# Gated attention kernel: stage 1 unrolled with a single LayerNorm, stepwise input preparation, paired rounding, later head norms and another load order

## The edit

The loop is gone: all 64 units and the drain behind them are written out, for every engine. The two LayerNorms of the input become one, with the variance term v(1+eps)+eps^2. The preparation of the next input is cut into ten pieces, put at steps of their own; XQ has two buffers, and the matmuls read the context from CTXT, not from a copy. The head norms of a unit run at the head of the step after its statistics. The five FP8 rounding passes of the attention's output work on two units at once (1,024 elements for each partition, in place in CAT, three buffers), and its output projection runs for both units of a pair at every second step, one step later than before. The weights are loaded whole into the place of WL, without waiting for stage buffers; the later batches' tokens come after the weights of group 4, their context after all weights, and ACT and DVE split the weights of groups 1 and 2 earlier.

```diff
-CONSTS = (-0.5, EPS, 0.5, 1.0 / DH, 0.25, 0.5, 1.0 / DM, 0.25)
+CONSTS = (-0.5, EPS, 0.5, 1.0 / DH, 0.25, 0.5, 1.0 / DM, 0.25,
+          0.5, (1.0 + EPS) / DM, 0.25 * (1.0 + EPS), EPS * EPS)
...
         WH = place("WH", [P, G, KD, 768], F32R)
         WL = place("WL", [P, G, KD, 768], F32R)
+        wraw = place("wraw", [P, G, KD, 768], F32, at=region1 + 4 * G * KD * 768)
...
-        stage = place("stage", [P, 3, 768], F32)
-        XQ = place("XQ", [P, 4, KD, P], F32R)
-        CT = place("CT", [P, KD, P], F32)
+        XQ = place("XQ", [P, 2, 4, KD, P], F32R)
         lnT = place("lnT", [P, KD, P], F32)
-        n12 = place("n12", [P, 2, DM], F32)
+        n2 = place("n2", [P, DM], F32)
         qy = place("qy", [P, 1024], BF16)
         qm = place("qm", [P, 1024], BF16)
-        cy = place("cy", [P, 2, 512], BF16)
-        cm = place("cm", [P, 512], BF16)
-        CAT = place("CAT", [P, 2, 4, P], BF16)
+        CAT = place("CAT", [P, 3, 2, 4, P], BF16)
+        cm = place("cm", [P, 1024], BF16)
...
-        LAG_NORM, LAG_T, LAG_S, LAG_EXP, LAG_PT, LAG_O, LAG_ROUND, LAG_F = 1, 2, 3, 4, 5, 6, 7, 8
-        def schedule(eng, step):
-            for g in range(G):
-                step(0, g, 0)
-            with eng.Fori(1, NB - 1) as b:
-                for g in range(G):
-                    step(b, g, 1)
-            for g in range(G):
-                step(NB - 1, g, 2)
-            for g in range(LAG_F):
-                step(NB, g, 3)
-        def unit(b, g, lag, kind):
-            if kind == 0 and g < lag or kind == 3 and g >= lag:
-                return None
-            ub = b if g >= lag else b - 1
-            return G * b + (g - lag), (g - lag) % G, ub
+        LAG_STATS, LAG_NORM, LAG_T, LAG_S, LAG_EXP, LAG_PT, LAG_O, LAG_ROUND, LAG_ADD, LAG_F = 1, 2, 2, 3, 4, 5, 6, 7, 8, 9
+        UNITS = NB * G
+        def schedule(step):
+            for n in range(UNITS + LAG_F):
+                step(n, lambda lag, n=n: n - lag if 0 <= n - lag < UNITS else None)
+        def pair_end(u):
+            return u if u is not None and u % 2 else None
+        FIRST_PREP = ("stats", 2), ("norm", 3), ("T", 4), ("scale0", 5), ("scale1", 5), ("clip", 6), ("and", 6), \
+            ("magic", 6), ("add", 6), ("finish0", 7), ("finish1", 7)
+        NEXT_PREP = ("stats", -4), ("norm", -3), ("T", -1), ("scale0", 0), ("scale1", 1), ("clip", 2), ("and", 3), \
+            ("magic", 4), ("add", 5), ("finish0", 6), ("finish1", 7)
+        def prep_at(n, name):
+            for c in range(1, NB):
+                if n == G * (c - 1) + dict(FIRST_PREP if c == 1 else NEXT_PREP)[name]:
+                    return c
+            return None
+        HIGH_AT = {0: 3, 1: 4, 2: 5, 3: 6, 4: 7}
+        LOW_AT = {0: 2, 1: 3, 2: 4, 3: 5, 4: 6, 5: 7}
+        TOKENS_AT = UNITS + 1
...
-            n = 0
             for g in range(G):
-                for k in range(KD):
-                    if n >= 3:
-                        sp.wait_ge(wh_done, n - 2)
-                        sp.wait_ge(wl_done, n - 2)
-                    sp.dma_start(stage[:, n % 3, 0:768], wqkv_in[:, g, k, :]).then_inc(stage_in[n % 3], 16)
-                    n += 1
+                if g == 0:
+                    for k in range(KD):
+                        sp.dma_start(wraw[:, g, k], wqkv_in[:, g, k, :]).then_inc(wraw_in[k], 16)
+                else:
+                    sp.dma_start(wraw[:, g], wqkv_in[:, g]).then_inc(wx_in[g], 16)
                 sp.dma_start(WX[:, g], wkvx_in[:, g]).then_inc(wx_in[g], 16)
-                if g == 0:
+                if g == 4:
                     sp.dma_start(X[:, 1:NB, :], x_in[1:NB].rearrange("b p d -> p b d")).then_inc(x_in_s[1], 16)
-                    sp.dma_start(CTXT[:, 1:NB], ctxT_in[:, 1:NB]).then_inc(ctx_in_s[1], 16)
+            sp.dma_start(CTXT[:, 1:NB], ctxT_in[:, 1:NB]).then_inc(ctx_in_s[1], 16)
...
+            def batch_rstd(c):
+                mean_rstd(c, lambda i, m: lsm[:, i:i + m].unsqueeze(2), lambda i, m: lst[:, i:i + m].unsqueeze(2),
+                          1, 2, ln_stats, ln_marks, eps=11)
...
             def out_scale(u, g):
-                wait(act, cat_done, u - 1)
+                q = u // 2
+                wait(act, F_done, 2 * (q - 2))
                 act.wait_ge(O_done, u + 1)
                 for j in range(4):
-                    last = nc.scalar.activation(cy[:, g % 2, P * j:P * j + P], pO[:, j], ACT.Identity,
+                    last = nc.scalar.activation(CAT[:, q % 3, u % 2, j], pO[:, j], ACT.Identity,
                                                 scale=rsm[:, 4 * g + j:4 * g + j + 1])
                 last.then_inc(co_y, 1)
...
-            for n in range(KD):
-                split_high(n)
+            split_high(0)
             act.wait_ge(first_T_done, 1)
             prep_lnT(0)
+            split_high(1)
             act.wait_ge(qaff_done, 1)
             act.wait_ge(rsm_done, 1)
-            def step(b, g, kind):
-                if kind == 0 and g + 1 < G:
+            for n in range(KD, 3 * KD):
+                split_high(n)
+            def step(n, live):
+                u = live(LAG_NORM)
+                if u is not None:
+                    normalise_last(u, u % G)
+                u = live(LAG_O)
+                if u is not None:
+                    out_scale(u, u % G)
+                u = live(LAG_EXP)
+                if u is not None:
+                    exponentials(u, u % G)
+                u = live(LAG_PT)
+                if u is not None:
+                    evacuate_probs(u, u % G)
+                u = live(0)
+                if u is not None:
+                    evacuate_projection(u, u % G)
+                u = live(LAG_T)
+                if u is not None:
+                    evacuate_queries(u, u % G)
...
             def prep_stats(c):
-                wait(dve, n1_done, c)
-                dve.wait_ge(x_in_s[0 if isinstance(c, int) and c == 0 else 1], 16)
-                nc.vector.bn_stats(lst[:, 0], X[:, c, :]).then_inc(ln_stats, 1)
-            def prep_norm1(c):
-                dve.wait_ge(ln_rstd, 2 * c + 1)
-                nc.vector.tensor_scalar(n12[:, 0], X[:, c, :], lsm[:, 0, MEAN:MEAN + 1], lsm[:, 0, RSTD:RSTD + 1], ALU.subtract, ALU.mult)\
-                    .then_inc(n1_done, 1)
-                dve.wait_ge(n1_done, c + 1)
-                nc.vector.bn_stats(lst[:, 1], n12[:, 0]).then_inc(ln_stats, 1)
-            def prep_norm2(c):
-                dve.wait_ge(ln_rstd, 2 * c + 2)
-                nc.vector.tensor_scalar(n12[:, 1], n12[:, 0], lsm[:, 1, MEAN:MEAN + 1], lsm[:, 1, RSTD:RSTD + 1], ALU.subtract, ALU.mult)\
-                    .then_inc(n2_done, 1)
+                dve.wait_ge(x_in_s[min(c, 1)], 16)
+                nc.vector.bn_stats(lst[:, :], X[:, c, :]).then_inc(ln_stats, 1)
+            def prep_norm(c):
+                dve.wait_ge(ln_rstd, c + 1)
+                wait(dve, lnT_done, c)
+                nc.vector.tensor_scalar(n2[:, :], X[:, c, :], lsm[:, MEAN:MEAN + 1], lsm[:, RSTD:RSTD + 1],
+                                        ALU.subtract, ALU.mult).then_inc(n2_done, 1)
...
-            def prep_finish(c):
-                wait(dve, P_done, G * c)
+            def prep_finish(c, h):
+                wait(dve, P_done, G * (c - 1))
                 dve.wait_ge(qi_t, c + 1)
-                nc.vector.tensor_tensor(XQ[:, :, :, :].rearrange("p t k s -> p (t k s)"), qy[:, :], qm[:, :],
-                                        ALU.subtract)
-                dve.wait_ge(ctx_in_s[0 if isinstance(c, int) and c == 0 else 1], 16)
-                nc.vector.tensor_copy(CT[:, :, :], CTXT[:, c]).then_inc(xq_done, 1)
+                cols = slice(512 * h, 512 * h + 512)
+                last = nc.vector.tensor_tensor(XQ[:, c % 2, 2 * h:2 * h + 2].rearrange("p t k s -> p (t k s)"),
+                                               qy[:, cols], qm[:, cols], ALU.subtract)
+                if h == 1:
+                    last.then_inc(xq_done, 1)
...
-            def out_finish(u, g):
-                wait(dve, F_done, u - 1)
-                dve.wait_ge(co_t, u + 1)
-                nc.vector.tensor_tensor(CAT[:, g % 2].rearrange("p j s -> p (j s)"), cy[:, g % 2], cm[:, :],
-                                        ALU.subtract).then_inc(cat_done, 1)
+            def out_round(q):
+                y = CAT[:, q % 3].rearrange("p h j s -> p (h j s)")
+                dve.wait_ge(co_y, 2 * q + 2)
+                clip(y, co_clip)
+                exponent(y, cm[:, :], co_clip, co_and, q + 1)
+                magic(cm[:, :], co_and, co_m, q + 1)
+            def out_finish(q):
+                y = CAT[:, q % 3].rearrange("p h j s -> p (h j s)")
+                add_magic(y, cm[:, :], co_m, co_t, q + 1)
+                dve.wait_ge(co_t, q + 1)
+                nc.vector.tensor_tensor(y, y, cm[:, :], ALU.subtract).then_inc(cat_done, 1)
...
             prep_stats(0)
+            prep_norm(0)
             split_low(0)
```

(216 more changed lines are left out.)

79 lines of the change are left out of this document (26 added, 53 removed).

## What the kernel has to compute

```python
def _div_clamp_fp8(x, scale):
    y = jnp.clip(x.astype(jnp.float32) / scale, -448.0, 448.0)
    y = y.astype(jnp.bfloat16).astype(jnp.float32)
    return y.astype(jnp.float8_e4m3fn).astype(jnp.float32)
def _ln(x, w, b):
    mu = jnp.mean(x, axis=-1, keepdims=True)
    var = jnp.mean(jnp.square(x - mu), axis=-1, keepdims=True)
    return (x - mu) * jax.lax.rsqrt(var + EPS) * w + b
...
ln_out = _ln(hidden_states, ln_w, ln_b)
q = _ln(fp8_linear(ln_out, wq), qln_w, qln_b)       # 16 heads of 128
k = _ln(fp8_linear(ln_out, wk), kln_w, kln_b)       # 8 groups of 128
v = fp8_linear(ln_out, wv)
core = gqa(q, k, v)                                 # softmax(q k^T / sqrt(d)) v
qx = _ln(fp8_linear(ln_out, wqx), qxln_w, qxln_b)
kx, vx = split(cond @ w_kv_x.T); kx = _ln(kx, kxln_w, kxln_b)
xout = gqa(qx, kx, vx)
catq = _div_clamp_fp8(concat(core, xout), proj_smooth)
x = x + tanh(g_xattn) * (catq @ wproj.T) * (proj_in_scale * proj_w_scale)
```

## Baseline

| | |
|---|---|
| median of three runs | 751.52 us |
| the profiled execution, own time | 749.02 us |
| its span in the profile | 747.2 us |
| PE busy | 642.8 us (86%) |
| DVE busy | 528.3 us (71%) |
| ACT busy | 495.9 us (66%) |
| POOL busy | 310.6 us (42%) |
| chain that ended last | PE 29%, DVE 28%, ACT 22%, issue 8%, POOL 8%, DMA 3% |

### One profiled run, no edit

How to read it: one execution, slowest core, us unless ns; L and a number is a source line. 1 busy time by engine, 2 the same in 40 slices (tenths; PEclk the granted TensorE clock), 3 DMA queues, 4 the chain that set the end, 5 groups by cost and what they waited for, 6 DMA issues and landing times.

```text
span 747.2 us, 14834 instructions
## 1 busy us (share of the span) xinstructions
PE 642.8 (86%) x4350; PEld 575.0 (77%) x4350; DVE 528.3 (71%) x1664; ACT 495.9 (66%) x1560; POOL 310.6 (42%) x834
## 2 busy tenths in 40 slices
PE   0878999999999999999999967689999886069996
PEld 0768898997988988979989956568777675069995
DVE  4789999999999999999999896764464574200000
ACT  4499998998998998998989986442222363012221
POOL 2645654755655646547545540760010124401112
PEclk9998999999999999999999998699999998579998
DMA  8671000000000000000000320771000291263000
GB/s 276 165 200 41 1 2 1 0 0 0 0 0 0 0 0 0 0 0 0 0 0 13 146 93 1 295 214 43 1 1 1 98 375 36 113 141 121 13 16 22
DMA packets 15497, 45.38 MB, mean 61 GB/s; under 512 B 2230, under 2 KB 5890, under 8 KB 13024
## 3 DMA queue, kind: packets, MB, share of 16 engines
q1 hardware_dynamic: 13472, 39.62, 15.7%
q0 software_dynamic: 1984, 5.25, 2.7%
HBM read 40.13 MB, written 7.10 MB: 63 GB/s over the span
## 4 chain that ended last, share of the span: by engine, by line
PE 29%; DVE 28%; ACT 22%; issue 8%; POOL 8%; DMA 3%; DVEq 0%; POOLq 0%; SPq 0%; ACTq 0%
PE PS L1277 7%; ACT prob L525 7%; DVE nrm L831 6%; DVE st L824 6%; PE PS L1427 5%; PE PS L1295 5%; PE PS L1416 4%; POOL sm L423 3%; ACT cy L565 3%; ACT KT L541 2%; ACT raw L518 2%; ACT QT L533 2%; DVE nmax L818 2%; DMA DIN<-ein 2%; ACT WH L509 2%
## 5 line engine op out<-in xcount | busy, mean ns | idle before, releaser
L1159 PE MATMUL PS<-WL,XQ 128*128 128x256 f32 (+1 forms) x512 | 132.1, 298 | 14.7 <-DVE CT L803 10.7
L409 POOL TENSOR_TENSOR sm<-st 128x6 f32<-128x6 f32 (+3 forms) x76 | 17.6, 232 | 291.8 <-DVE st L824 151.5
L1159 PE MATMUL PS<-WH,XQ 128*128 128x256 f32 (+1 forms) x512 | 125.4, 286 | 0.0
L1159 PEld LDWEIGHTS PS<-WL,XQ 128*128 128x128 f32 x512 | 101.8, 199 | 19.6 <-DVE CT L803 13.0
L525 ACT ACTIVATE prob<-PS,nmax 128x128 f32<-128x128 f32 x256 | 91.9, 392 | 24.3 <-DVE nmax L818 24.0
L1159 PEld LDWEIGHTS PS<-WH,XQ 128*128 128x128 f32 x512 | 102.2, 200 | 0.0
L423 POOL TENSOR_TENSOR sm<-sm,consts 128x6 f32<-128x6 f32 (+3 forms) x76 | 99.6, 1310 | 6.0
L831 DVE TENSOR_SCALAR nrm<-raw,sm 128x128 f32<-128x128 f32 x320 | 87.8, 341 | 6.0 <-POOL sm L423 4.5
L1187 PE MATMUL PS<-KT,QT 128*128 128x128 f32 x512 | 71.1, 282 | 14.7 <-ACT prob L525 13.6
L824 DVE BATCH_NORM_STATS2 st<-raw 128x6 f32<-128x128 f32 x384 | 80.0, 276 | 4.6 <-ACT V L519 4.6
L565 ACT ACTIVATE cy<-PS,rsm 128x128 bf16<-128x128 f32 x256 | 78.3, 462 | 4.5 <-PE PS L1201 4.5
(11 more groups left out here) (193 smaller groups left out, 1576.4 us busy)
## 6 DMA issues: line engine op xcount, KB each, us to landing
WI<-wiwo SPq DMA_DIRECT2D x8, 1024.0 KB, 8.4
WO<-wiwo SPq DMA_DIRECT2D x8, 1024.0 KB, 10.4
stage<-wqkv SPq DMA_DIRECT2D x16, 384.0 KB, 4.1
W<-w SPq DMA_DIRECT2D x3, 1408.0 KB, 7.2
ein<-zeros SPq DMA_DIRECT2D x16, 160.6 KB, 3.5
DIN<-ein SPq DMA_DIRECT2D x1, 2248.8 KB, 13.7
WX<-wkvx SPq DMA_DIRECT2D x8, 256.0 KB, 3.4
WP<-wproj POOLq DMA_DIRECT2D x4, 512.0 KB, 7.1
```

Source lines behind the costliest of these rows:

```text
L1159: mm(pP[:, bank, a:a + w1 - w0], XQ[:, t, k], W[:, g, k, w0:w1], start=(k == 0 and W is WL), stop=(k == KD - 1 and W is WH))
```

## Expected

Stage 1 was taken as bound by PE, DVE and ACT, all nearly full. Savings of 19 (looped batches), 2 (last batch), 3.5 and 5 (opening), less 3 (drain), make 26.5 us: 751.5 to 725 us, range 713 to 737.

## Timing with the edit

Slower: a run takes 6.0% more time than it did.

The changed kernel took 793.35 us (median of four runs, 791.3 to 795.23) against 748.87 us for the kernel before on the same chip (median of four runs): ratio 1.0605, 95% interval 1.0569 to 1.0641. The profiled execution's span is 789.5 us against 747.2 us.

The account below looks back on a forecast made before the run.

Parts of the forecast that it names:

- The ring gets a whole step of slack: Stage 1: the cycle of statistics, POOL, head norms and next statistics gains one step of slack; no separate saving given.
- The change takes load off DVE: Stage 1: DVE's busy time falls from 49.26 to about 45.3 us a batch.
- A pass over two units costs 692 ns where two passes cost 2 x 417: Stage 1, DVE's paired passes: 0.14 us saved for each of five passes and four pairs, about 2.9 us a batch.
- The preparation is spread: Stage 1: the next input's preparation on DVE no longer comes in lumps PE and ACT wait for; no separate size.
- That last batch: Stage 1's last batch, with its slow first step: 2 us saved.
- Then PE and ACT set the pace: Stage 1 steps: 6.03 us plus 0.2 for input transposes, 48.4 us a batch; six looped batches save 19 us.
- The opening: Kernel start: one norm less and its POOL round save 3.5 us before first projection; weight splits in idle ACT time, 5.
- earlier weight splits: Opening: splits of two weight groups move into ACT's idle time, saving 5 us.
- The drain: After the last units: output projection one step later and later token statistics cost 3 us; stages 2 to 4 stay.
- The strongest way to the other side: Stage 1 rival: maxima, exponentials, reciprocal, scaled probabilities to PE hold steps at 6.45 us; 760 us; chance of slower 0.03.

## Looking back

### Why the prediction was wrong

The prediction said 725 us, faster; the kernel took 793.35 us, 6% slower. The main cause: the step of stage 1 (from one unit's statistics to the next unit's) is now set by a ring of statistics on DVE, a chain of eight small instructions on POOL, norms on DVE and the next unit's statistics. The change left the ring closed, made the rounding passes of the attention's output that DVE runs beside POOL's chain twice as wide, and put a piece of the input preparation into every step; and POOL's instructions stand still while such a pass runs. In batches 1 to 6 the chain grew from 3.27 us on average (2.95 to 4.06) to 4.57 us (3.55 to 4.96), and the step from 6.45 to 7.39 us. That is 45.1 us; everything else together gave 2.8 us back, and the span grew by 42.3 us. Two runs show it. With nothing changed but two calls exchanged, so that DVE starts a unit's statistics before the norms of the unit in front, the kernel took 736.67 us, 56.7 us less, with all passes as wide as they were: the ring carries the loss. With the rounding passes on one unit again and the ring still closed it took 746.73 us, 46.6 us less: the width of the passes stretches the ring.

- "The ring gets a whole step of slack." This step failed. The norms moved from the end of one step to the head of the next, and DVE takes its instructions in order (where the norms waited 1.84 us for POOL, the next statistics stood still behind them): the end of a step and the head of the next are the same place. On DVE, statistics, all other work of the step, norms, next statistics stood in the same order before and after. A lag counted in steps isn't slack; what counts is whether anything of the ring's next turn is issued ahead of the wait. With the two calls exchanged, DVE waited 1.9 us for POOL in the whole kernel instead of 87.5.
- "The change takes load off DVE." Right: 505.1 us busy instead of 528.3, and 46.47 us in a middle batch instead of 49.26 (45.3 was forecast). It bought nothing, since in the kernel before DVE's own work only just covered the ring: in seven of eight steps POOL's chain of 3.0 to 3.4 us plus 2.82 us of norms and statistics is 5.8 to 6.2 us, beside 6.16 us of DVE work a step, and DVE waited 4.5 us for POOL in the whole kernel. With less to do and a longer chain beside it, it stood waiting for POOL, 87.5 us in all.
- "A pass over two units costs 692 ns where two passes cost 2 x 417." Right as a price on DVE, wrong as the only price. Beside passes over two units the chain of the last batch took 3.55 us (three passes of 0.42 to 0.43 us) and 4.14 us (two of 0.68 to 0.69 us), beside five passes over one unit 3.21 us in the kernel before. With the passes on single units again, and nothing else changed, 46.6 us came back, though DVE is then busy 18.7 us more.
- "The preparation is spread" over the steps. It was, and each piece then stretched the chain of its own step: the step took 7.39 us on average in the batches that hold pieces, 6.7 us in the last, which holds none. That last batch, forecast to save 2 us, cost 3.8 us. With the pieces back in lumps at their old steps the kernel took 777.82 us, 15.5 us less. With these pieces and the single-unit passes both put back it took 745.66 us, so the two overlap: once the passes are short, the places of the pieces change the time by 1.1 us, within what the runs spread.
- "Then PE and ACT set the pace", at the last batch's 6.03 us. Mis-sized as well. The 6.03 us was the ring's own turn, 3.21 + 2.82, which the prediction had itself read there, and no measure of what PE and ACT can do. With the ring opened, steps took 6.33 us, held by a second ring through ACT's exponentials and its copies out of PSUM and DVE's statistics, norms and maxima. Six middle batches then took 305.9 us against 309.6 before: 3.7 us gained where 19 were forecast, even without the ring.
- The opening, 3.5 us before the first projection and 5 us by earlier weight splits: the first came (first projection at 16.18 us against 19.73), the second only in part, because the ring also holds the steps of batch 0. The statistics of batch 1 started 4.8 us earlier, and 11.1 us earlier with the ring opened, though 0.9 us of the difference between these two lie ahead of the first projection, where the exchange changes nothing. PE's granted clock from 40 to 60 us was 0.74 after, 0.84 before and 0.91 with the ring opened; its part in this was not separated.
- The drain, forecast 3 us longer: everything behind the last unit's statistics, stages 2 to 4 included, was 1.9 us shorter.
- The strongest way to the other side was named as a ring through maxima and exponentials, at 760 us. That side, slower, had been given 3 chances in 100. The side was right, the ring was another one, and its price was missed by 33 us, because the paired passes were priced at 0.1 us a step of DVE's time and not by POOL's standstill.

The written-out code was not at fault: with single-unit passes and the old places of the preparation it took 745.66 us, 0.9965 of the kernel before, though the gain lies at both ends and its six middle batches took 5.9 us more than before. That VectorE's passes hold POOL is read from the ends of instructions in the traces: of 385 POOL instructions in batches 1 to 7 of the kernel after, 195 took 0.33 us or more, and each of them ended 0.04 to 0.09 us after a DVE pass. No kernel was run in which the passes had the same length and did not hold POOL; the nearest thing in the traces is DVE's maxima, a pass of 0.67 us out of PSUM, inside which 110 of these 385 ran, in 0.20 to 0.23 us each. Whether norms placed behind the maxima would open the second ring too wasn't tried, and neither was the exchange together with single-unit passes.

### What to carry to other kernels

Before work is taken off the busiest engine, write down for each wait of an in-order engine what it has issued ahead of it; moving a wait from the end of a step to the head of the next changes nothing; exchanging it with the next turn's first instruction was worth 7% here. Where GpSimd's small instructions lie in a ring with VectorE, count VectorE's passes as part of GpSimd's time, and try several short passes in place of one wide one, even if VectorE is busier for it. And a step time taken from a stretch that itself waits is the length of that wait, not the speed of the other engines.

### What was not expected of the hardware

- A GpSimd instruction on 6 elements a partition took 0.19 to 0.20 us with nothing beside it and up to 1.95 us beside VectorE's passes. It stayed held over two and more passes that stood back to back: 0.68 + 0.68 us of passes, 1.35 us of instruction.
- The maxima, a reduction out of PSUM of 0.67 us, did not hold it: GpSimd's first two instructions took 0.20 and 0.22 us while it ran.
- In the batch without preparation the chain followed the length of the single passes and not their sum. Five passes of 0.28 to 0.45 us in a step, 1.7 us in all, left it at 3.21 to 3.40 us; three of 0.42 to 0.43 us, 1.3 us in all, made it 3.55; two of 0.68 to 0.69 us, 1.4 us in all, made it 4.14 (the scaling of the probabilities stands in every one of these steps). Where each pass starts beside the chain counts too, and was not varied by itself.
